# Product-key stage: GpSimd's products wait for the tile's last comparison, and VectorE's top-k chain is ordered by semaphores

### What is the reference?

```python
q = (x @ Wq + bq).reshape(-1, 8, 128)                    # 8 heads
s1 = einsum('bhc,hnc->bhn', q[..., :64], keys[:, 0])     # 64 keys each
s2 = einsum('bhc,hnc->bhn', q[..., 64:], keys[:, 1])
s1t, i1 = top_k(s1, 8); s2t, i2 = top_k(s2, 8)
all_scores = (s1t[..., :, None] + s2t[..., None, :]).reshape(-1, 8, 64)
all_idx = (i1[..., :, None] * 64 + i2[..., None, :]).reshape(-1, 8, 64)
scores, best = top_k(all_scores, 8)
indices = take_along_axis(all_idx, best, axis=-1)        # 8 x 8 of 4096 experts
inner = einsum('bd,bhkd->bhk', x, w_down[indices])
vals = relu(inner) * softmax(scores)
out = einsum('bhk,bhkd->bd', vals, w_up[indices])
```

### What was edited?

- GpSimd's first product of a tile also waits for that tile's fourth one_u comparison (`onehot`).
- The split of the expert number into u and v moves from four GpSimd operations to two of VectorE. To that end the v index is stored by its distance from the middle of the 64 second keys, as j - 31.5 (ScalarE adds it as a bias), the comparison row is 0.5 to 31.5, and the rows of w_down and w_up are laid out to match on the host. GpSimd keeps the split of the softmax weights (`split_p`).
- Every drain of the top-k chain and of the one-hots on VectorE gives way to a semaphore that VectorE waits on itself; ext's steps are done in two halves.
- The order of VectorE's list changes: the product weigh(t, 1) comes right behind the comparisons, index searches are put between other links, and the comparison one_v of the next tile is done in two halves within the top-k chain.
- ScalarE does the exponential ahead of the expansion of the indices, with the relus around it cut 3, 1, 4 in place of 2, 2, 4.

```diff
+            nc.gpsimd.memset(middle[:], 0.5 - NV)
+            pool.drain()
+            nc.gpsimd.tensor_scalar(iota_v[:], iota_u[:, 0:NV], 0.5, None, ALU.add)
...
                         pool.wait_ge(relu_rdy, (t + 1) * NG)
+                        pool.wait_ge(onehot, (t + 1) * GP)
                     nc.gpsimd.tensor_tensor(*weigh_args(t, c, k, g_sb[:, slot, :])).then_inc(vals_pool, 1)
 
-            def expert_numbers(t):
+            def split_p(t):
                 both = [P, 2, HK]
                 pool.wait_ge(z_rdy, t + 1)
                 nc.gpsimd.tensor_tensor(p32[:].rearrange("p (h k) -> p h k", h=H), pe_[:],
@@ -405,15 +413,8 @@
                     pool.wait_ge(uvpT_ps, t)
                 nc.gpsimd.tensor_copy(uvp[:, 2], p32[:].unsqueeze(1).to_broadcast(both))
                 pool.drain()
-                nc.gpsimd.tensor_tensor(uvp[:, 3], p32[:].unsqueeze(1).to_broadcast(both), uvp[:, 2], ALU.subtract)
-                pool.wait_ge(ij_rdy, t + 1)
-                nc.gpsimd.tensor_scalar(jhi[:, 0], ij[:, 1], float(NV), None, ALU.is_ge)
-                nc.gpsimd.tensor_scalar(jhi[:, 1], ij[:, 1], float(NV), float(NV), ALU.is_ge, ALU.mult)
-                pool.drain()
-                nc.gpsimd.tensor_tensor(uvp[:, 0], ij[:, 0:1].to_broadcast(both), jhi[:, 0:1].to_broadcast(both), ALU.add)
-                nc.gpsimd.tensor_tensor(uvp[:, 1], ij[:, 1:2].to_broadcast(both), jhi[:, 1:2].to_broadcast(both), ALU.subtract)
-                pool.drain()
-                nc.gpsimd.engine_nop().then_inc(uvp_rdy, 1)
...
                 for s in range(2):
-                    last = nc.scalar.mul(i8e[:, s], i8[:, :, s, :].rearrange("p h a -> p a h")
-                                         .unsqueeze(3).to_broadcast([P, TOP, H, TOP]), 2.0 - s)
+                    each = i8[:, :, s, :].rearrange("p h a -> p a h").unsqueeze(3).to_broadcast([P, TOP, H, TOP])
+                    if s:
+                        last = nc.scalar.activation(i8e[:, s], each, ACT.Identity, bias=middle[:, 0:1])
+                    else:
+                        nc.scalar.mul(i8e[:, s], each, 2.0)
                 last.then_inc(i8e_rdy, 1)
...
-                    relu_inner(t + 1, 0, 2)
+                    relu_inner(t + 1, 0, 3)
+                if t + 2 < NT:
+                    softmax_exp(t + 2)
+                if t + 1 < NT:
+                    relu_inner(t + 1, 3, 4)
                 if t + 2 < NT:
                     expand_indices(t + 2)
-                if t + 1 < NT:
-                    relu_inner(t + 1, 2, 4)
-                if t + 2 < NT:
-                    softmax_exp(t + 2)
                 if t + 1 < NT:
                     relu_inner(t + 1, 4, NG)
...
             def half_max(t):
                 dve.wait_ge(sc_sb, 2 * t + 2)
                 for n in range(2 * H):
-                    V.max(m8[:, n // 2, n % 2, :], sc[:, t % 2, n // 2, n % 2, :])
-                dve.drain()
-
-            def half_index(t, q):
-                if q == 0 and t:
-                    dve.wait_ge(i8e_rdy, t)
-                for n in range(q * H, q * H + H):
+                    last = V.max(m8[:, n // 2, n % 2, :], sc[:, t % 2, n // 2, n % 2, :])
+                last.then_inc(m8_rdy, 1)
+
+            def half_index(t, first, stop):
+                if first == 0:
+                    dve.wait_ge(m8_rdy, t + 1)
+                    if t:
+                        dve.wait_ge(i8e_rdy, t)
+                for n in range(first, stop):
                     last = V.max_index(i8[:, n // 2, n % 2, :], m8[:, n // 2, n % 2, :], sc[:, t % 2, n // 2, n % 2, :])
-                if q:
+                if stop == 2 * H:
                     last.then_inc(idx_rdy, 1)
 
             def pair_scores():
                 V.tensor_tensor(pair_s[:], m8[:, :, 0, :].unsqueeze(3).to_broadcast([P, H, TOP, TOP]),
-                                m8[:, :, 1, :].unsqueeze(2).to_broadcast([P, H, TOP, TOP]), ALU.add)
-                dve.drain()
-
-            def pair_best(t):
+                                m8[:, :, 1, :].unsqueeze(2).to_broadcast([P, H, TOP, TOP]), ALU.add).then_inc(pair_rdy, 1)
+
+            def pair_max(t):
+                dve.wait_ge(pair_rdy, t + 1)
                 for n in range(H):
-                    V.max(b8[:, n, :], pair_s[:, n].rearrange("p a b -> p (a b)"))
-                dve.drain()
+                    last = V.max(b8[:, n, :], pair_s[:, n].rearrange("p a b -> p (a b)"))
+                last.then_inc(b8_rdy, 1)
+
+            def pair_index(t):
+                dve.wait_ge(b8_rdy, t + 1)
                 if t:
                     dve.wait_ge(p_done, t)
                 V.tensor_tensor(pe_[:], b8[:], b8[:, :, 0:1].to_broadcast([P, H, TOP]),
                                 ALU.subtract).then_inc(best, 1)
                 for n in range(H):
-                    V.max_index(bi[:, n, :], b8[:, n, :], pair_s[:, n].rearrange("p a b -> p (a b)"))
-                dve.drain()
+                    last = V.max_index(bi[:, n, :], b8[:, n, :], pair_s[:, n].rearrange("p a b -> p (a b)"))
+                last.then_inc(bi_rdy, 1)
+
+            def positions(t):
+                flat = bi[:].rearrange("p h k -> p (h k)")
+                dve.wait_ge(bi_rdy, t + 1)
+                V.tensor_scalar(bab[:, 1], flat, TOP - 1, None, ALU.bitwise_and)
+                V.tensor_scalar(bab[:, 0], flat, 3, None, ALU.logical_shift_right).then_inc(bab_rdy, 1)
+                dve.wait_ge(pexp, t + 1)
+                V.tensor_reduce(pz[:, 0], pe_[:], AX.X, ALU.add).then_inc(z_sum, 1)
 
             def expert_numbers(t):
 
                 both = [P, 2, HK]
-                flat = bi[:].rearrange("p h k -> p (h k)")
-                V.tensor_scalar(bab[:, 1], flat, TOP - 1, None, ALU.bitwise_and)
-                V.tensor_scalar(bab[:, 0], flat, 3, None, ALU.logical_shift_right)
-                dve.wait_ge(pexp, t + 1)
-                V.tensor_reduce(pz[:, 0], pe_[:], AX.X, ALU.add)
-                dve.drain()
-                V.tensor_tensor(ext[:], bab[:].unsqueeze(2).to_broadcast([P, 2, TOP, HK]),
-                                iota8[:].unsqueeze(1).to_broadcast([P, 2, TOP, HK]), ALU.is_equal)
+                steps = 8 * t
+
+                dve.wait_ge(bab_rdy, t + 1)
+                for s in range(2):
+                    V.tensor_tensor(ext[:, s], bab[:, s:s + 1].to_broadcast([P, TOP, HK]), iota8[:],
+                                    ALU.is_equal).then_inc(ext_step, 1)
                 if t:
                     dve.wait_ge(p_done, t)
-                V.reciprocal(pz[:, 1], pz[:, 0])
-                dve.drain()
+                dve.wait_ge(z_sum, t + 1)
+                V.reciprocal(pz[:, 1], pz[:, 0]).then_inc(z_rec, 1)
+                dve.wait_ge(i8e_rdy, t + 1)
+                for s in range(2):
+                    dve.wait_ge(ext_step, steps + s + 1)
+                    V.tensor_tensor(ext[:, s], ext[:, s], i8e[:, s].rearrange("p a h k -> p a (h k)"),
+                                    ALU.mult).then_inc(ext_step, 1)
+                dve.wait_ge(z_rec, t + 1)
                 V.tensor_scalar(pz[:, 2], pz[:, 1], P_UNIT, None, ALU.mult).then_inc(z_rdy, 1)
-                dve.wait_ge(i8e_rdy, t + 1)
-                V.tensor_tensor(ext[:], ext[:], i8e[:].rearrange("p s a h k -> p s a (h k)"), ALU.mult)
-                dve.drain()
-                V.tensor_tensor(ext[:, :, 0:4], ext[:, :, 0:4], ext[:, :, 4:8], ALU.add)
-                dve.drain()
-                V.tensor_tensor(ext[:, :, 0:2], ext[:, :, 0:2], ext[:, :, 2:4], ALU.add)
-                dve.drain()
+                for s in range(2):
+                    dve.wait_ge(ext_step, steps + 3 + s)
+                    V.tensor_tensor(ext[:, s, 0:4], ext[:, s, 0:4], ext[:, s, 4:8], ALU.add).then_inc(ext_step, 1)
+                for s in range(2):
+                    dve.wait_ge(ext_step, steps + 5 + s)
+                    V.tensor_tensor(ext[:, s, 0:2], ext[:, s, 0:2], ext[:, s, 2:4], ALU.add).then_inc(ext_step, 1)
+                for s in (1, 0):
+                    dve.wait_ge(ext_step, steps + 7 + s)
+                    V.tensor_tensor(ij[:, s], ext[:, s, 0], ext[:, s, 1], ALU.add).then_inc(ij_rdy, 1)
                 if t:
-                    dve.wait_ge(uvp_rdy, t)
-                V.tensor_tensor(ij[:], ext[:, :, 0], ext[:, :, 1], ALU.add).then_inc(ij_rdy, 1)
+                    dve.wait_ge(uvpT_ps, t)
+                dve.wait_ge(ij_rdy, 2 * t + 1)
+                V.scalar_tensor_tensor(uvp[:, 1], ij[:, 1:2].to_broadcast(both), -1.0, ij[:, 1:2].to_broadcast(both),
+                                       ALU.mult, ALU.max)
+                dve.wait_ge(ij_rdy, 2 * t + 2)
+                V.scalar_tensor_tensor(uvp[:, 0], ij[:, 1:2].to_broadcast(both), 0.0, ij[:, 0:1].to_broadcast(both),
+                                       ALU.is_ge, ALU.add).then_inc(uv_rdy, 1)
 
             def token_pairs(row, n, values):
```

(88 more changed lines are left out.)

### Where does the old version spend its time?

One profiled execution on the slowest core, in us unless ns is written; L12 is line 12 of the kernel. 1 busy time (PEld: TensorE's weight loads), 2 busy tenths in 40 slices (PEclk: granted clock), 3 DMA queues, 4 the chain that ended last, 5 costly groups with the idle time before them and its releaser, 6 DMA issues.

```text
span 1363.1 us, 24162 instructions
## 1 busy us (share of the span) xinstructions
PE 1091.6 (80%) x7848; PEld 835.8 (61%) x7848; DVE 1032.9 (76%) x2991; ACT 689.3 (51%) x1457; POOL 643.4 (47%) x530
## 2 busy tenths in 40 slices
PE   4386785867943888888888878789999898979997
PEld 2354554545532777777777778455665655656675
DVE  4697685976828999999999997387585876844587
ACT  1484674856713344344434433277484775815433
POOL 7474361743623776876677665154260542610000
PEclk9698897998977899898899989899899899978999
DMA  3300000000000000000000001100000000000000
GB/s 78 142 1 1 0 0 0 0 0 0 1 31 1 1 2 2 2 2 2 1 2 2 1 2 40 77 1 1 0 0 0 0 0 1 1 1 1 1 8 23
DMA packets 6425, 14.63 MB, mean 11 GB/s; under 512 B 1855, under 2 KB 4482, under 8 KB 5762
## 3 DMA queue, kind: packets, MB, share of 16 engines
q1 hardware_dynamic: 5314, 11.42, 2.4%
q0 software_dynamic: 1024, 2.10, 0.6%
HBM read 12.47 MB, written 1.05 MB: 10 GB/s over the span
## 4 chain that ended last, share of the span: by engine, by line
issue 32%; DVE 31%; PE 25%; POOL 6%; DVEq 3%; ACT 2%; POOLq 1%; DMA 0%; ACTq 0%; SPq 0%
DVE one_u L927 6%; DVE w_v L921 5%; PE quad L1349 4%; PE quad L1097 4%; PE bank L1344 4%; DVE a_eT L730 4%; DVE i L865 3%; PE quad L1109 3%; POOL wu L346 2%; DVE vals L936 2%; DVE m L858 2%; DVE bi L883 2%; POOL a_en L364 1%; DVEq L920 1%; DVE a_negmax L717 1%
## 5 line engine op out<-in xcount | busy, mean ns | idle before, releaser
L364 POOL TENSOR_TENSOR a_en<-a_e,a_rrec 128x512 f32<-128x512 f32 x256 | 265.1, 1040 | 300.7 <-DVE a_rrec L724 282.9
L717 DVE TENSOR_REDUCE a_negmax<-bank 128x1 f32<-128x512 f32 x256 | 176.1, 691 | 44.7 <-PE bank L1295 28.3
L463 ACT ACTIVATE a_e<-bank,a_negmax 128x512 f32<-128x512 f32 x256 | 176.3, 689 | 64.2 <-DVE a_negmax L717 53.6
L1097 PE MATMUL quad<-ident,a_en 128*128 128x128 f32 x1024 | 166.4, 287 | 42.1 <-DVE a_eT L730 35.2
L1097 PEld LDWEIGHTS quad<-ident,a_en 128*128 128x128 f32 x1024 | 112.4, 145 | 135.4 <-issue 121.7
L730 DVE TENSOR_TENSOR a_eT<-quad,a_eT 128x512 fp32r<-128x512 f32 x256 | 172.6, 676 | 4.5 <-ACT a_eT L472 4.3
L1109 PE MATMUL quad<-a_eT,a_v 128*128 128x512 f32 x512 | 174.1, 431 | 1.0 <-DVE a_eT L730 0.9
L396 POOL TENSOR_TENSOR vals<-relu_in,g_sb 128x512 f32<-128x512 f32 x80 | 141.3, 1792 | 40.4 <-ACT g_sb L590 21.3
L472 ACT CAST a_eT<-quad 128x512 fp32r<-128x512 f32 x256 | 148.0, 578 | 15.2 <-PE quad L1097 15.2
L1237 PE MATMUL bank<-xnT,wd 128*128 128x128 f32 x1024 | 129.0, 283 | 3.1 <-ACT relu_in L557 1.3
L1237 PEld LDWEIGHTS bank<-xnT,wd 128*128 128x128 f32 x1024 | 121.5, 195 | 8.8 <-ACT relu_in L557 8.4
(11 more groups left out here) (210 smaller groups left out, 2023.2 us busy)
## 6 DMA issues: line engine op xcount, KB each, us to landing
wd<-in_pk_down SPq DMA_DIRECT2D x1, 2048.0 KB, 8.3
wu<-in_pk_up SPq DMA_DIRECT2D x1, 2048.0 KB, 12.8
wu<-in_moe_w SPq DMA_DIRECT2D x2, 1024.0 KB
out<-h SPq DMA_DIRECT2D x4, 256.0 KB, 2.3
wd<-in_num_rows SPq DMA_DIRECT2D x1, 512.0 KB
vals<-in_pk_wqT SPq DMA_DIRECT2D x1, 512.0 KB, 3.7
vals<-in_pk_keys SPq DMA_DIRECT2D x1, 512.0 KB, 4.6
wd<-in_a_wq SPq DMA_DIRECT2D x1, 512.0 KB
```

The source lines that it names most:

```text
L364: nc.gpsimd.tensor_tensor(m.en[:, s % 3, :], m.e[:, s % 3, :], m.rrec[:, s % 4:s % 4 + 1].to_broadcast([P, S]), ALU.mult).then_inc(a.nr, 1)
L463: nc.scalar.activation(m.e[:, s % 3, :], bank[LOGITS[s % 3]][:, :], ACT.Exp, bias=m.negmax[:, s % 4:s % 4 + 1], accum_out=m.rowsum[:, s % ...
L717: V.tensor_reduce(m.negmax[:, s % 4:s % 4 + 1], bank[LOGITS[s % 3]][:, :], AX.X, ALU.max, negate=True).then_inc(a.mx, 1)
L1097: last = tp(bank[2 + s % 2][:, c * P:(c + 1) * P], m.en[:, s % 3, c * P:(c + 1) * P], ident[:])
```

### How fast was the old version?

| | before |
|---|---|
| median of three runs | 1363.96 us |
| the profiled execution, its time / its span | 1364.92 / 1363.1 us |
| granted TensorE clock, mean | 0.919 |
| busy: PE / DVE / ACT / POOL | 80% / 76% / 51% / 47% |
| chain that ended last: issue / DVE / PE / POOL | 32% / 31% / 25% / 6% |
| busy in 440 to 870 us: PE / DVE / ACT / POOL | 358.26 / 392.62 / 161.21 / 296.10 us |

### What was expected?

VectorE was taken to bound the loop: 26.49 - 1.8 (comparisons) - 0.8 (drains) + 0.9 (splits, uvp) = 24.8 us a tile. About 14 tiles give 24 us, two earlier ones 1 to 2: 1363.96 - 25 = 1339 us, range 1328 to 1350.

### Faster or slower?

Run time went down by 1.6%.

| | before | after |
|---|---|---|
| median | 1363.21 us | 1342.49 us (1340.91 to 1345.91) |
| ratio | | 0.9842 (95% interval 0.9817 to 0.9867) |
| the profiled execution, its time / its span | 1364.92 / 1363.1 us | 1341.92 / 1340.1 us |
| granted TensorE clock, mean | 0.919 | 0.931 |
| DVE busy / POOL busy | 1032.9 / 643.4 us | 1020.9 / 500.4 us |

The kernel is 1.6% faster. The page after, in slices of 33.5 us: GpSimd's row falls most in the middle, and TensorE stands ahead of VectorE in the chain.

A forecast was written before the change was run, and what follows sets the result against it.

The forecast's parts named there:

- VectorE bounds the loop: In the product-key loop, VectorE is a solid row of work, 26.49 us a tile; TensorE's own period is at most 23.2.
- 1.8 us from the comparisons: The four one_u comparisons on VectorE fall from 6.43 to 4.62 us a tile once GpSimd's work beside them is away.
- both parts that it named: GpSimd's products, which began inside the one_u comparisons, and its uvp arithmetic, which also overlapped them; both away give 1.8 us.
- Half of the drains' 1.6 us comes back as semaphore waits: On VectorE, ten drains of 0.16 us go, 1.6 us a tile; half returns as waits between dependent links, net 0.8.
- 0.36 for the splits: On VectorE, six split instructions a tile add about 0.06 us each.
- The products now run beside maxima and index searches: GpSimd's products, later by about 1.5 us a tile, lie beside VectorE's maxima and index searches; no cost was put on this.
- the forecast 24.8 or less: The loop's period a tile after the change: 24.8 us, 1.7 less than before and still above TensorE's 23.2.
- The two tiles ahead of the loop: The two tiles ahead of the product-key loop bring 1 to 2 us of the gain.
- The rival of no gain: GpSimd's products start 1.5 us later, stay slow, and shift ScalarE and TensorE; time near 1364 us; within 0.3%: 0.06.

### Why was the prediction right, and which terms of its sum were not?

**The main cause.** The product-key loop was bound by VectorE, whose list was full, and the change took about 3.4 us of waiting out of a tile's list and put 2.2 us of new time in. (one_u are the four comparisons that make one-hot rows, pair_s is the addition that makes the pair scores, uvp the split of the expert number; a chunk is a quarter of the spread weights, which TensorE makes for VectorE's products.) Two parts pay, of like size. (1) Ten drains a tile on VectorE: with them put back, and all else kept, the kernel took 1367.2 us, no faster than before (ratio 1.0019, interval 1.0007 to 1.0032), and a plain tile 26.91 us in place of 25.37. (2.7 us of what that kernel lost lie ahead of the first maxima, where no drain stands.) (2) GpSimd's work beside the four one_u comparisons: they fell from 6.43 to 4.62 us a tile, and the wait for the last comparison, put alone into the old kernel, made it 0.8% faster (1353.8 us, ratio 0.992). There the comparisons fell only to 5.13 us, as the uvp arithmetic stayed on GpSimd. The parts do not add up to the total of 1.6%, as the change also costs VectorE time.

**The account of one plain tile,** 26.49 to 25.37 us, from the two traces and the run with the drains back:

| | us |
|---|---|
| one_u comparisons, 6.43 to 4.62 | -1.81 |
| ten drains (run with them back) | -1.54 |
| two uvp operations on VectorE, 616.18 to 616.86 | +0.68 |
| pair_s, 0.75 to 1.31 from start to next start (the 0.75 holds a drain) | +0.56 |
| waiting for chunk 2 | +0.41 |
| the rest: split steps, semaphore waits (by difference) | +0.58 |
| sum | -1.12 |

**"VectorE bounds the loop": right.** Dead time put back on VectorE, ten drains read at 0.16 us each, lengthened the tile by 1.54 us, nearly their whole price, and moving two pieces of VectorE's list brought another 0.5%.

**"1.8 us from the comparisons": right, by both parts that it named.** In a tile of the kernel before, the four took (minimum, median, maximum in ns):

```profile
L927 DVE TENSOR_TENSOR one_u<-iota_u,uv x4: 1257/1444/2515, 605.0 to 609.0; 128x2048 f16<-128x2048 f16 x4
```

Undisturbed ones take 1210. One product makes the 2515, that is 1.31 us; GpSimd's uvp arithmetic makes the other 0.5. The product and the comparison, from the same tile:

```profile
608.21 2.18 POOL L396 TENSOR_TENSOR vals<-relu_in,g_sb 128x512 f32<-128x512 f32 x1 [0.25 <-ACT g_sb L590]
608.96 2.52 DVE L927 TENSOR_TENSOR one_u<-iota_u,uv 128x2048 f16<-128x2048 f16 x1
```

The comparison ended at 611.48, 1.09 us after the product's end at 610.39: it did most of its work once the product was through. The Trainium skill (SBUF — State Buffer, "SBUF: two separate sides") says that GpSimd and a VectorE operation with two SBUF inputs take one pair of ports under an exclusive lock, the later one blocking. The trace agrees on which operations suffer: one_u and pair_s, with two SBUF inputs, are stretched, and the sixteen maxima take 2.11 us with or without products beside them. It agrees on how long, too, as far as GpSimd's rough spans can tell, once GpSimd's own waiting is taken off. Its comparison of 128x64 elements and its addition of 128x128 took 0.43 and 0.42 us ahead of the loop, beside VectorE's maxima; beside w_v and one_u in the loop the same two took 4.59 and 1.02 us, most of it waiting:

```profile
422.57 0.43 POOL L411 TENSOR_SCALAR jhi<-ij 128x64 f16<-128x64 f16 x1
423.15 0.42 POOL L413 TENSOR_TENSOR uvp<-ij,jhi 128x128 f16<-128x128 f16 x1
...
600.84 4.59 POOL L411 TENSOR_SCALAR jhi<-ij 128x64 f16<-128x64 f16 x1
605.57 1.02 POOL L413 TENSOR_TENSOR uvp<-ij,jhi 128x128 f16<-128x128 f16 x1
```

So an addition has about 0.42 us of work with which to hold a comparison, and it stretched one by 0.23 us or less; a product has about 1.5 us and stretched one by 1.31.

**"Half of the drains' 1.6 us comes back as semaphore waits": the term that was mis-sized.** A drain costs about what was read, 0.15 us for 0.16, but the semaphores took less of it back. The split steps and semaphore waits together cost 0.58 us by difference, where the forecast had 0.8 for the waits and 0.36 for the splits: 0.6 us too little gain. The Trainium skill (VectorE: DVE Perf Modes, "The DRAIN you can't avoid") reports that a chain of copies with a semaphore after each took no longer than one with a single semaphore at the end; no run here has the chain without its semaphores, so none shows their price alone. What the runs show is that drains on top of the semaphores cost another 1.54 us a tile.

**"The products now run beside maxima and index searches": the step that failed.** They also run beside pair_s, the one link in that stretch with two SBUF inputs, and it gave back 0.56 us in the tile of the account; the sum had no term for it. It gives back more or less by which engine is held: in the tile of the account pair_s took 1.38 us and GpSimd's last product 2.02, in another pair_s 2.86 and that product 1.59. Over the thirteen tiles pair_s took 0.67 to 2.86 us. And with VectorE's second product, weigh(t, 2), ahead of the index searches VectorE reaches it before TensorE has made chunk 2: 0.41 us here, up to 1.37 in other tiles, another term that the sum lacked. These 1.0 us are why the tile took 25.37 us and not the forecast 24.8 or less; that the sum still came out within 0.6 us is luck, as the too pessimistic drains and waits hid part of the error. With that product behind eight index searches and pair_s behind all sixteen, the plain tile fell to between 24.7 and 25.2 us and the kernel to 1336.3 us (ratio 0.9783).

**The total.** The forecast gain was 25 us, the measured one 20.7 by the medians, and that they lie so near is partly luck. The profiled spans differ by 23.0 us. The thirteen tiles from the second on gave 13.5 of these, 1.04 a tile, where 1.7 a tile makes 22. Of the 4.0 us ahead of the loop, 3.4 had been gained before the top-k of the first tiles began: VectorE's first maxima started at 403.68 in place of 407.10, most of it for another reason given below. The two tiles ahead of the loop, for which the forecast had 1 to 2 us, gave the other 0.5. And 2.6 us lie behind the loop, where the programs are the same. So about 5 of the 23.0 us come from nothing that the forecast named.

**The rival of no gain,** that later products would hold up ScalarE, TensorE and with them the loop, did not come about. It needed products as slow as before, and they were faster: off the comparisons the five took 8.0 us in a row where they had taken 9.2 (7.65 for four, 1.53 for the fifth). They started 1.6 us later and ended at 608.6, 17.1 us behind w_v's start, where before they ended at 618.07, 17.4 us behind it.

**What the wait itself is worth in the new kernel** is less than its reason suggests. Without it the kernel took 1347.1 us (1344.99 to 1347.68), 0.3% more than with it (1340.91 to 1345.91), a difference hardly clear of the noise; in the profiles the first fourteen tiles took 3.1 us more. A product began beside the fourth comparison in every second tile only. With the uvp split back on GpSimd and the wait kept it took 1348.9 us, and with neither the wait nor the split on VectorE 1347.0, since GpSimd, held for 4.6 us beside w_v, came late of itself. These three do not differ clearly from each other. What the new order of the lists and the drains give without each other was not taken apart: no run here has the old order without drains.

### What carries over to other kernels?

On the engine that bounds a loop, count the drains: each is dead time of its own (0.15 us here, ten to a tile). Semaphores between the links, with independent work put in between, gave back about 0.96 of these 1.54 us, the cost of splitting some steps in two already taken off. When another engine's work is moved off one operation, list what it then lies beside, and look there for operations with two SBUF inputs; put those where the other engine is idle. And on a full engine a piece that needs another engine's result goes behind work that needs nothing: that, with the pair sum moved away from the other engine's work, was worth 6 us here.

### What did the runs show of the hardware that was not expected?

GpSimd is held as much as it holds: its subtraction on 128x128 elements took 4.62 us when it began beside w_v (VectorE, 4.4 us, two SBUF inputs) and 0.43 us in most tiles of the kernel before, its comparison on 128x64 elements 4.59 us beside w_v, 1.26 us beside a one_u comparison and 0.43 us beside maxima. So a long GpSimd row can be a short operation that waits. In the variant with neither the new wait nor the split on VectorE this delay kept the products off the comparisons as well as a semaphore did.

Ahead of the loop GpSimd stood idle for 2.85 us between two of its own operations in the kernel before, and for 0.20 us after, with no wait that the profile shows. The rows are the first layer-norm step of each, before and then after:

```profile
398.00 3.14 POOL L423 TENSOR_SCALAR xn<-h,mv,rstd 128x128 f32<-128x128 f32 x4 [2.85 <-issue]
```

```profile
394.93 3.13 POOL L424 TENSOR_SCALAR xn<-h,mv,rstd 128x128 f32<-128x128 f32 x4 [0.20 <-issue]
```

TensorE and through it VectorE's first maxima wait for it, so about 2.7 us of the span's gain seems to be this. VectorE's idle time ahead of its first maxima is 13.06 us in the old kernel with and without the new wait, and 10.1 to 10.8 us in the new one and all its variants. What makes it was not tried.

Behind the loop, where the programs are the same, the kernel before took 498.0 us at a granted clock of 0.95 and the kernel after 495.4 at 0.96. The other profiles fell near one or the other: 497.9 us with the wait alone in the old kernel and 497.8 with neither the wait nor the split on VectorE; 495.4 to 495.9 in the other four. So 2.6 us of the profiled span's gain need not be the change's, and differences of 2 or 3 us between two of these kernels need not be the edit's. What makes the two levels was not found.
